# The low-rank inputs of gate and up are turned by a transposing transfer instead of by TensorE

## The edit

For chunks 1 to 15 the four transposes on TensorE and the copy of `tst_gu` on VectorE are gone. SyncE waits until VectorE has written the rows of both tiles and issues one transposing transfer from `texp_gu` (128x512, fp16) straight to `tst_gu`. It stands in SyncE's order behind the spread of B's low part (and behind `turn_qh` in the steady chunks) and ahead of the gather of A of down. Chunk 0 is turned as before, with a semaphore of its own. The matrix products, their operands and the buffers stay the same.

```diff
+            def turn_t(i):
+                held((s_texp, TILES * (i + 1)))
+                sp.dma_start_transpose(tst_gu[:, :, :, :, :].rearrange("p s c j n -> p (s c) (j n)"),
+                                       texp_gu[:, :, :, :, :].rearrange("p s c m l -> p (s c m l)")).then_inc(s_tst, 16)
@@ SyncE, start
             spread_b_gu(LO_LANES, b_lo)
+            turn_t(1)
             sp.wait_ge(s_ad_lo, 1)
             gather_a_d(expert)
@@ SyncE, body(i)
                         turn_qh(s)
+                turn_t(i + 1)
+                if kept is None:
                     store_y(i - 1, 0)
                     held((s_e, TILES * (i - KEPT)))
                 gather_a_d(expert)
@@ TensorE
-                pe.wait_ge(s_tst, i + 1)
+                pe.wait_ge(s_tst, 16 * i)
@@ TensorE, body, chunk 0
                     down_lora(i)
-                    dense_half(1, 1, 0)
-                    turn_t_gu(i + 1)
-                    dense_half(1, 1, 1)
+                    dense_pair(1, 1)
@@ TensorE, body, the others
                 down(i, 1)
-                if not last:
-                    turn_t_gu(i + 1)
@@ VectorE, each body
                 t_gu_rows(i + 1, 1)
-                tst_gu_copy(i + 1)
```

More of the change, by code:

```diff
@@ L273, in adaln_ffn @@
         s_tdhi = sem("t_d_hi_made")
-        s_tst = sem("tst_gu_made")
+        s_tst_first = sem("first_tst_gu_made")
+        s_tst = sem("tst_gu_turned_in")
         s_tstd = sem("tst_d_made")
@@ L659, in lora_a, with turn_first_t @@
                     mm.then_inc(s_a, 1)
-            def turn_t_gu(i):
-                pe.wait_ge(s_texp, TILES * (i + 1))
+            def turn_first_t():
+                pe.wait_ge(s_texp, TILES)
                 for s in range(TILES):
@@ L695, in dense_pair @@
                         dense_tile(m, c, bank, False, first)
-            def dense_half(p, bank, half):
-                for c in range(G2):
-                    dense_tile(tiles(p)[half], c, bank, False)
             def lora_pair(p, bank):
@@ L764, in first_gate_up @@
                 pe.wait_ge(s_const, 48)
-                turn_t_gu(0)
-                pe.wait_ge(s_tst, 1)
+                turn_first_t()
+                pe.wait_ge(s_tst_first, 1)
                 dense_pair(3, at[3], first=True)
@@ L1315, in t_d_lanes, with first_tst_gu @@
                 last.then_inc(s_tstd, 1)
-            def tst_gu_copy(i):
-                dve.wait_ge(s_tt, i + 1)
+            def first_tst_gu():
+                dve.wait_ge(s_tt, 1)
                 v.tensor_copy(tst_gu[:, :, :, :, :].rearrange("p s c j n -> p (s c j n)"),
-                              ps_xh[0:LR, 0:TILES * G2 * P]).then_inc(s_tst, 1)
+                              ps_xh[0:LR, 0:TILES * G2 * P]).then_inc(s_tst_first, 1)
             def d_scale(i, s):
@@ L1429, in first_body @@
                 t_gu_rows(1, 1)
-                tst_gu_copy(1)
             def second_body():
@@ L1447, in second_body @@
                 b_lo_part(4, 0, B_ALL)
-                tst_gu_copy(2)
             def third_body():
@@ L1475, in third_body @@
                     ternary_round(m)
-                tst_gu_copy(3)
                 for m in ROUND_LATER[0][5:]:
@@ L1534, in _ @@
             b_lo_part(1, *B_RANGES[0])
-            tst_gu_copy(0)
+            first_tst_gu()
             weight_lo(9)
```

## What the kernel has to compute

```python
def lora_add(base, inp, A, B):
    Ab = A[layer_idx][lora_indices]
    Bb = B[layer_idx][lora_indices]
    t = einsum('bri,bni->bnr', Ab, inp)
    return base + einsum('bor,bnr->bno', Bb, t) * 0.5
gate = lora_add(einsum('bnh,fh->bnf', x, W_gate), x, A_gate, B_gate)
up = lora_add(einsum('bnh,fh->bnf', x, W_up), x, A_up, B_up)
act = silu(gate) * up
down = lora_add(einsum('bnf,hf->bnh', act, W_down), act, A_down, B_down)
g = bitlinear(down, w_gate); u = bitlinear(down, w_up)   # rounded rows, ternary weights
h = square(relu(g)) * u
out = x + bitlinear(h, w_down)
```

## Where the time went without the edit

| | before |
|---|---|
| median of 3 runs | 1043.49 us (1043.02 to 1043.78) |
| profiled execution, its own time | 1040.66 us |
| span of the profile | 1038.8 us |
| TensorE matmul busy | 1019.9 us, 98% |
| VectorE busy | 607.8 us, 59% |
| ScalarE busy | 367.2 us, 35% |
| GpSimd busy | 143.6 us, 14% |
| mean granted TensorE clock | 0.996 |
| queue 1 (SyncE's transfers) | 44.5% of 16 DMA engines' span |

### Its profile

The page is one execution under the profiler, slowest core; times in us unless marked ns, Lnnn a source line. Parts: engine busy times, 40 slices in busy tenths (PEclk is TensorE's granted clock), DMA queues, the critical chain, the costliest instruction groups (busy, mean ns, idle before and its releaser), DMA issues.

```text
span 1038.8 us, 25491 instructions
## 1 busy us (share of the span) xinstructions
PE 1019.9 (98%) x9899; PEld 710.8 (68%) x9899; DVE 607.8 (59%) x1356; ACT 367.2 (35%) x486; POOL 143.6 (14%) x104
## 2 busy tenths in 40 slices
PE   9799999999999999999999999999999999999997
PEld 7567776758677585766858667586775857668443
DVE  6664557672836638375483745738366383753486
ACT  5517454522415133241431514224151332412274
POOL 1412010201101011110101102011010111101050
PEclk9999999999999999999999999999999999999999
DMA  9979769455434444543346334454444445430333
GB/s 311 326 261 288 200 191 259 121 139 156 131 105 146 107 128 129 140 145 95 105 129 166 127 87 123 137 152 129 109 148 108 120 129 146 147 89 22 77 73 102
DMA packets 139405, 150.81 MB, mean 145 GB/s; under 512 B 72641, under 2 KB 112322, under 8 KB 137442
## 3 DMA queue, kind: packets, MB, share of 16 engines
q1 hardware_dynamic: 126482, 126.27, 44.5%
q10 hardware_dynamic: 12880, 23.96, 7.3%
HBM read 86.31 MB, written 8.39 MB: 91 GB/s over the span
## 4 chain that ended last, share of the span: by engine, by line
PE 87%; DVE 4%; SPq 4%; DMA 2%; issue 1%; ACT 1%; POOL 0%; ACTq 0%; DVEq 0%
PE ps_o L636 10%; PE ps_o L637 10%; PE ps_o L638 10%; PE ps_u L874 6%; PE ps_g L636 5%; PE ps_u L636 5%; PE ps_u L637 5%; PE ps_u L638 5%; PE ps_g L637 5%; PE ps_g L638 5%; PE ps_g L719 4%; PE ps_u L721 4%; PE ps_g L857 2%; SPq L461 1%; PE ps_o L719 1%
## 5 line engine op out<-in xcount | busy, mean ns | idle before, releaser
L1634 POOL TENSOR_TENSOR act_area<-gact,act_area 128x512 f16<-128x512 f32 x96 | 124.2, 1294 | 834.6 <-DVE act_area L1352 834.6
L1349 DVE SCALAR_TENSOR_TENSOR gact<-ps_u,gact 128x512 f32<-128x512 f32 x64 | 43.8, 685 | 182.8 <-ACT gact L1057 182.8
L636 PE MATMUL ps_g<-x_hi,wg_hi 128*128 128x256 f16 x504 | 137.7, 273 | 0.5 <-DVE gact L1349 0.5
L636 PE MATMUL ps_u<-x_hi,wu_hi 128*128 128x256 f16 x504 | 138.0, 274 | 0.0
L636 PE MATMUL ps_o<-wd_both,act_area 128*128 128x512 f16 (+1 forms) x352 | 134.2, 381 | 3.9 <-DVE wd_both L1245 3.0
L637 PE MATMUL ps_u<-x_lo,wu_hi 128*128 128x256 f16 x504 | 137.9, 274 | 0.0
L638 PE MATMUL ps_u<-x_hi,wu_lo 128*128 128x256 f16 x504 | 137.8, 273 | 0.0
L638 PE MATMUL ps_g<-x_hi,wg_lo 128*128 128x256 f16 x504 | 137.7, 273 | 0.0
L637 PE MATMUL ps_g<-x_lo,wg_hi 128*128 128x256 f16 x504 | 137.7, 273 | 0.0
L637 PE MATMUL ps_o<-wd_both,act_area 128*128 128x512 f16 (+1 forms) x352 | 134.0, 381 | 0.0
L638 PE MATMUL ps_o<-wd_both,act_area 128*128 128x512 f16 (+1 forms) x352 | 133.9, 380 | 0.0
(11 more groups left out here) (243 smaller groups left out, 2113.7 us busy)
## 6 DMA issues: line engine op xcount, KB each, us to landing
b_raw<-in_b_all SPq DMA_DIRECT2D x120, 204.0 KB, 3.9
b_gu<-b_hi SPq DMA_DIRECT2D x30, 688.0 KB, 5.7
qhT_area<-in_a_d_all SPq DMA_DIRECT2D x128, 88.0 KB, 2.0
b_gu<-b_lo SPq DMA_DIRECT2D x15, 688.0 KB, 8.0
x_stage<-in_xc SPq DMA_DIRECT2D x15, 512.0 KB, 3.6
xres<-in_x SPq DMA_DIRECT2D x28, 256.0 KB, 2.8
out<-xres SPq DMA_DIRECT2D x28, 256.0 KB, 2.4
x_stage<-in_a_gu_all SPq DMA_DIRECT2D x104, 64.0 KB, 2.7
```

Source lines behind the costliest of these rows:

```text
L636: pe.matmul(psum_out, l_hi, r_hi, start=first, stop=False)
L1349: v.scalar_tensor_tensor(out=a, in0=banks[bank][1][0:M, 0:n * CH], scalar=gate_unscale * ACT_SCALE, in1=a, op0=ALU.mult, op1=ALU.mult).the ...
L1634: nc.gpsimd.tensor_tensor(act_lo[0:M, 2 * p:2 * p + n].rearrange("p a n -> p (a n)"), gact[0:M, p % 2, 0:n].rearrange("p a n -> p (a n)"), ...
```

## Expected

TensorE, its matmuls busy for 98% of the span, was taken to bound the kernel. Transposes -4.0, removed border wait -1.6 and late transfer +1.5 summed to -4.1 us, so 1039.4 us, range 1036.8 to 1042.3 us.

## Timing with the edit

Change in run time: -0.2%.

| | before | after |
|---|---|---|
| median | 1043.49 us (1040.79 to 1044.72, 15 runs) | 1040.81 us (1038.15 to 1042.74, 15 runs) |
| ratio to before | | 0.998, 95% interval 0.997 to 0.9989 |
| span of the profile | 1038.8 us | 1036.6 us |
| TensorE matmul busy | 1019.9 us | 1011.7 us |
| VectorE busy | 607.8 us | 604.0 us |

The change makes the kernel faster by 0.2%: by the ratio 2.1 us (0.002 x 1043.49), with an interval of 1.1 to 3.1 us. Timed once more it came to 0.9975 (0.9963 to 0.9986), 2.6 us. The medians of the table lie 2.7 us apart.

A forecast was written before the change was run, and what follows sets the result against it.

The forecast's parts named there:

- The four transposes leave TensorE, and a steady chunk is shorter by what they cost: On TensorE, four transposes removed per chunk save 0.21 to 0.32 us; fifteen turns give about 4.0 us.
- The transfer lands in time: In steady chunks the transposing transfer lands near 921, about 3.5 us before the next gate and up, so they pay nothing.
- The wait of 1.6 us at the border of chunks 2 and 3 is gained: TensorE's wait there for VectorE's rows ahead of its transposes goes, as it continues with B of down: 1.6 us gained.
- A loss of 1.5 us where chunks 1 and 2 meet, behind the spread of B: Behind the spread of B's low part, the turn lands near 121.7; TensorE wants t at about 120.2: 1.5 us lost.
- The delayed gathers have slack: The gathers of A of down, delayed by the change, have many microseconds of slack.

## Afterwards

### Why the prediction was right, and which term was off

**The four transposes leave TensorE, and a steady chunk is shorter by what they cost: right.** The prediction took 0.21 to 0.32 us a chunk from the trace, 0.27 on average; the period of a steady chunk fell from 63.00 to 62.77 us, 0.23 us. The size was a little high because the step behind the last product of down grew from 0.21 to 0.31 us when the transposes went: those two products with the four transposes between them were 0.53 us apart and are 0.31 us apart now. TensorE was busy 98% of the span and waited for almost nothing in these chunks, so all of it was gained. This is the main cause of the measured 0.2%: with the turns of chunks 4 to 15 alone moved to transfers the kernel took 0.9972 of the time before (0.9961 to 0.9984), 2.9 us less, and 12 x 0.23 = 2.8 us. The whole change gave 2.1 and 2.6 us in two measurements, with about 1 us to either side.

**The transfer lands in time: right.** It was expected to take 2.5 us, as that of a rounded activation of the same size, and to leave 3.5 us spare (4.2 us by the prediction's own numbers: rows complete at 918.25, plus 2.5, and the next gate and up at 924.95). It took 2.4 us at the median and landed 4 us ahead of the next gate and up in a steady chunk. With no turn made at all the steady period is 62.76 us against 62.77, so it costs nothing there. The Trainium skill, in "VectorE: DVE Perf Modes" (The three transpose paths), puts a 128x128 bf16 transpose at 390 ns on TensorE and 1309 ns through the DMA crossbar. In "Rules for kernel authors" the same page of the Trainium skill advises TensorE where PSUM will do as the destination, and the crossbar otherwise. The trace agrees with the order of the two: four fp16 blocks cost TensorE 0.23 us of its time, and the transfer of all four took 2.4 us to land. Here the turned t is read from the buffer `tst_gu`, and PSUM was only a stop on the way that VectorE had to copy out. In this kernel the slower path was the better one, because TensorE's time bounds it and the transfer had 4 us of slack.

**The wait of 1.6 us at the border of chunks 2 and 3 is gained: wrong, though the wait went.** The prediction booked it in full. Moving the first three turns alone gave a ratio of 1.0001 (0.9989 to 1.0013): nothing, within 1.2 us either way. In place of the old wait TensorE waited elsewhere. It now waits 1.3 us in chunk 3 for a block that VectorE takes from PSUM behind the rounding of ternary weights. That wait was 1.3 us also in a kernel with no transfer at all, and with the first three turns left on TensorE VectorE took the block at the same time (195.04 against 195.02 us), but TensorE came 1.6 us later and did not wait. So it comes from TensorE's earlier arrival. Since the path behind the wait was not followed, the term for chunks 1 to 3 was about 1 us of gain (1.6 and three turns, less 1.5) where nothing was measured.

**A loss of 1.5 us where chunks 1 and 2 meet, behind the spread of B: right in kind, off in size.** TensorE waited 0.6 us for it (0.4 to 0.6 in the other runs), not 1.5. The prediction let the transfer land 2 us behind the spread of B's low part ahead of it (119.7 and 121.7); the spread landed at 121.1 (117.04 plus 4.1) and the transfer at 122.2 (117.77 plus 4.4), 1.1 us behind it.

**The delayed gathers have slack: not right as said.** The gather of A of down has it, but the transfers behind it in SyncE's fixed order are also put off. ScalarE already waited 3.4 us for A of gate and up of chunk 3 before the change, and 4.5 us after it, and this A is what VectorE's rows and the last low part hang on: with it gathered ahead of the turned activations and of B, the unchanged kernel took 0.9949 of its time (0.9931 to 0.9967), 5.3 us less. So this border had a cause of its own, a late gather, which the transfer did not cure. And SyncE's queue now stands still for 7 us in chunk 0, waiting for the rows of chunk 1, so A of gate and up for chunk 2 is asked for 8.3 us later. Exchanging two transfers to fill these 7 us gave 0.9971 against 0.9975 beside it; leaving chunk 1's turn on TensorE, which removes the hold, gave 0.9962 (0.9947 to 0.9977) on another chip. So the hold may be what takes back the early gain, or it may cost nothing; between nothing and about 2 us is open.

In sum, 3.2 us forecast for twelve steady turns came out at 2.8, and 0.9 us forecast for the first three at about none: 1.3 us of the forecast 4.1 were not there. The forecast of 1039.4 us stood 1.4 us below the median of 1040.81.

### What to carry to other kernels

Where one engine is busy 98% of the time, work moved from it to a transfer is gained to the tenth of a microsecond in the loop, if the result's first reader comes later than the transfer's landing: read both off the timeline of one steady chunk. Do not book a removed wait as a gain before asking what the engine meets next, since an engine that arrives earlier meets the slower ones at the next place; and for each wait, follow what released it back to its first cause, which here was in good part one gather in a queue's order, worth more than the change. A gain at a border seen in a single trace should be checked against the granted clock and the start of both traces.

### What the runs showed that was not expected

- A wait of TensorE of 1.6 us was followed by a granted clock of 0.58 over 4 us in one run (about 1.7 us lost) and by none in another with the same wait. The executions of one kernel spread over 4.6 us (1038.15 to 1042.74), about twice the effect measured. Much of the spread goes with the clock: of 29 runs of the kernel before on one chip, the 12 with a mean granted clock of 0.996 or less took 1043.5 us at the median, the 11 with 0.998 or more 1041.3 us.
- A transposing transfer of 128x512 two-byte elements holds SyncE's issue for 1.19 us on a quiet queue and for 1.96 us behind the spread of B. Its latency was 2.4 us on the quiet queue and at most 4.4 us.
- The four transposes cost TensorE 0.22 to 0.23 us a chunk in all, although each of them is listed at 218 ns: they overlap in the pipeline.
